# A second buffer for the projection weights of a gated delta-rule layer

### Which function is being tuned?

```python
xn = layernorm(x) * ln_w + ln_b
q, k, v = (xn @ W.T).reshape(Bs, Ts, 16, 64)          # for Wq, Wk, Wv of 1024 x 128
alpha = sigmoid(xn @ Wa.T + ba)                        # 1024 x 128
aR = sigmoid(xn @ WaR.T + baR)                         # 1024 x 128
beta, gamma = sigmoid(xn @ Wb.T + bb), sigmoid(xn @ Wg.T + bg)
def step(S, R):                                        # over the 256 tokens, per head, 64 x 64 states
    kn = k_t / max(norm(k_t), 1e-12)
    r = clip(v_t - S.T @ kn, -1, 1)
    S = a_t[:, None] * S
    S = S + b_t * outer(kn, v_t - kn @ S)
    R = aR_t[:, None] * R
    R = R + g_t * outer(kn, r - kn @ R)
    o = S.T @ q_t + R.T @ q_t
attn = o.reshape(Bs, Ts, 1024) @ Wo.T + xn_in
```

### What was edited?

`wt` becomes a ring of two tiles; group g uses tile g % 2. The load of group g + 1 is asked for in the middle of group g (SyncE's step k with k % 16 = 8) and waits only until the v projections of group g - 1 are done. The dynamic DMA scratch, whose room the second tile takes, is set to 8192 bytes.

```diff
-        wt = sb("wt", WCOLS)
+        wts = ring("wt", 2, WCOLS)
...
-            def load_weights(n):
-                need(sp, "v_ps", n)
-                sp.dma_start(wt[:, :], win[(n // B) * P:(n // B + 1) * P, :]).then_inc(s["w_loaded"], 16)
+            def load_weights(g):
+                need(sp, "v_ps", (g - 1) * B)
+                sp.dma_start(wts[g % 2][:, :], win[g * P:(g + 1) * P, :]).then_inc(s["w_loaded"], 16)
...
-                if on(k + 4) and (k + 4) % B == 0:
-                    load_weights(k + 4)
+                if on(k) and k % B == B // 2 and k // B + 1 < QD:
+                    load_weights(k // B + 1)
...
-            def wcol(kind, p):
-                return wt[:, kind * 256 + p * P:kind * 256 + (p + 1) * P]
+            def wcol(n, kind, p):
+                return wts[n // B % 2][:, kind * 256 + p * P:kind * 256 + (p + 1) * P]
...
-                    ins = pe.matmul(PA0[:, p * T:(p + 1) * T], wcol(1, p), xh(n), start=True, stop=True)
+                    ins = pe.matmul(PA0[:, p * T:(p + 1) * T], wcol(n, 1, p), xh(n), start=True, stop=True)
...
-                        ins = pe.matmul(PA1[hd[h], c * P:(c + 1) * P], xh(n)[:, c * C:(c + 1) * C], wt[:, 4 * 256 + h * P:4 * 256 + (h + 1) * P],
+                        ins = pe.matmul(PA1[hd[h], c * P:(c + 1) * P], xh(n)[:, c * C:(c + 1) * C], wts[n // B % 2][:, 4 * 256 + h * P:4 * 256 + (h + 1) * P],
...
-    nc = _bacc.Bacc("TRN2", target_bir_lowering=False, num_devices=1)
+    nc = _bacc.Bacc("TRN2", target_bir_lowering=False, num_devices=1, dynamic_dma_scratch_size=8192)
```

More of the change, by code:

```diff
@@ L504, in project_kq @@
                 for p in range(2):
-                    ins = pe.matmul(PA0[:, p * T:(p + 1) * T], wcol(1, p), xh(n), start=True, stop=True)
+                    ins = pe.matmul(PA0[:, p * T:(p + 1) * T], wcol(n, 1, p), xh(n), start=True, stop=True)
                 ins.then_inc(s["k_ps"], 1)
                 for p in range(2):
-                    ins = pe.matmul(PA1[:, p * T:(p + 1) * T], wcol(0, p), xh(n), start=True, stop=True)
+                    ins = pe.matmul(PA1[:, p * T:(p + 1) * T], wcol(n, 0, p), xh(n), start=True, stop=True)
                 ins.then_inc(s["q_ps"], 1)
@@ L517, in project_a @@
                 for p in range(2):
-                    ins = pe.matmul(PA1[:, p * T:(p + 1) * T], wcol(2, p), xh(n), start=True, stop=True)
+                    ins = pe.matmul(PA1[:, p * T:(p + 1) * T], wcol(n, 2, p), xh(n), start=True, stop=True)
                 ins.then_inc(s["a_ps"], 1)
@@ L536, in project_r @@
                 for p in range(2):
-                    ins = pe.matmul(PA1[:, p * T:(p + 1) * T], wcol(3, p), xh(n), start=True, stop=True)
+                    ins = pe.matmul(PA1[:, p * T:(p + 1) * T], wcol(n, 3, p), xh(n), start=True, stop=True)
                 ins.then_inc(s["r_ps"], 1)
```

### Where does the old version spend its time?

How to read it: one execution, slowest core, us unless ns; L and a number is a source line. 1 busy time by engine, 2 the same in 40 slices (tenths; PEclk the granted TensorE clock), 3 DMA queues, 4 the chain that set the end, 5 groups by cost and what they waited for, 6 DMA issues and landing times.

```text
span 2271.3 us, 114185 instructions
## 1 busy us (share of the span) xinstructions
PE 2199.6 (97%) x49472; PEld 1842.3 (81%) x49472; DVE 1716.1 (76%) x3728; ACT 1045.6 (46%) x2137; POOL 1149.9 (51%) x2384
## 2 busy tenths in 40 slices
PE   8999987799999999999999999999999999999998
PEld 3454545688888888888888888888888888888887
DVE  5501015588888888888888888888888888888874
ACT  3333245355555455555555454545554555555520
POOL 0010004566665665566666566666666666666541
PEclk9999898699999999999999999999999999999988
DMA  3000000222222322222222222222223233333321
GB/s 95 0 1 0 22 0 17 69 68 68 68 68 66 81 55 63 67 68 68 68 68 68 73 68 70 68 63 68 68 68 80 68 70 73 72 73 73 72 67 33
DMA packets 336175, 134.90 MB, mean 59 GB/s; under 512 B 285504, under 2 KB 324544, under 8 KB 335680
## 3 DMA queue, kind: packets, MB, share of 16 engines
q1 hardware_dynamic: 334480, 125.24, 23.3%
q10 hardware_dynamic: 1200, 2.36, 0.3%
HBM read 66.69 MB, written 60.82 MB: 56 GB/s over the span
## 4 chain that ended last, share of the span: by engine, by line
PE 94%; DMA 2%; DVE 1%; issue 1%; POOL 1%; ACT 1%; SPq 0%; POOLq 0%; DVEq 0%; ACTq 0%
PE bank L571 12%; PE bank L596 5%; PE bank L587 5%; PE bank L419 4%; PE bank L432 4%; PE bank L617 3%; PE bank L608 3%; PE bank L505 3%; PE bank L673 3%; PE bank L641 3%; PE bank L732 3%; PE bank L518 3%; PE bank L537 3%; PE bank L528 3%; PE bank L661 3%; PE bank L548 3%
## 5 line engine op out<-in xcount | busy, mean ns | idle before, releaser
L1207 POOL TENSOR_TENSOR lane_t<-lane_n,lane_x 128x15 f32<-128x15 f32 (+7 forms) x960 | 289.9, 302 | 335.9 <-DMA lane_n<-n_dram 265.7
L571 PE MATMUL bank<-kq,Kt 64*64 64x96 f32 x8192 | 357.8, 232 | 5.7 <-DVE AS L978 4.2
L1210 POOL TENSOR_TENSOR lane_x<-lane_x,lane_t 128x15 f32<-128x15 f32 (+7 forms) x960 | 312.3, 325 | 75.2
L571 PEld LDWEIGHTS bank<-kq,Kt 64*64 64x64 f32 x8192 | 311.9, 135 | 10.8 <-issue 10.5
L1164 POOL TENSOR_TENSOR dk<-cum 128x512 f32<-128x512 f32 x64 | 69.7, 1088 | 294.7 <-DVE cum L927 294.7
L1401 ACT ACTIVATE kend<-Kt,ek 128x64 f32<-128x64 f32 x768 | 189.5, 336 | 0.0
L1357 ACT ACTIVATE dk<-ea,small 128x512 f32<-128x512 f32 x128 | 92.5, 722 | 202.2 <-DVE ea L913 109.2
L1181 POOL TENSOR_TENSOR KQF<-efull,kn 128x768 f32<-128x768 f32 x64 | 133.2, 2081 | 83.7 <-ACT efull L1379 83.6
L927 DVE TENSOR_TENSOR_SCAN cum<-rst,dk 128x512 f32<-128x512 f32 x128 | 155.4, 1214 | 2.4 <-ACT dk L1357 2.4
L978 DVE COPY_PREDICATED AS<-cst,bank 128x384 f32<-128x384 int32 x256 | 141.0, 576 | 9.5 <-PE bank L571 9.4
L869 DVE TENSOR_TENSOR dn<-bank,s3b 128x512 f32<-128x512 f32 x8 | 5.5, 692 | 174.7 <-PE bank L444 170.7
(11 more groups left out here) (163 smaller groups left out, 5994.0 us busy)
## 6 DMA issues: line engine op xcount, KB each, us to landing
k_dram<-kend SPq DMA_DIRECT2D x64, 384.0 KB, 3.0
kend_in<-k_dram SPq DMA_DIRECT2D x256, 96.0 KB, 2.4
XF<-x_dram SPq DMA_DIRECT2D x256, 64.0 KB, 2.4
lane_n<-n_dram SPq DMA_DIRECT2D x128, 124.0 KB, 3.1
x_dram<-lane_x SPq DMA_DIRECT2D x128, 124.0 KB, 2.4
n_dram<-AS SPq DMA_DIRECT2D x256, 32.0 KB, 2.0
n_dram<-AR SPq DMA_DIRECT2D x256, 32.0 KB, 1.7
wt<-in_win SPq DMA_DIRECT2D x4, 640.0 KB, 4.3
```

What stands on the lines that cost most here:

```text
L571: ins = pe.matmul(v3(dst[hd[h], o:o + kinds * C], kinds)[:, :, i * SUB:(i + 1) * SUB], Kt[hd[h], m * 96 + i * SUB:m * 96 + i * SUB + C], r ...
L1207: pool.tensor_tensor(tv, lane_n[:, m * SUB + m + 1:m * SUB + BASE].unsqueeze(2).to_broadcast([L, rows, m + 1]), xv[:, m, 0:m + 1].unsqueez ...
L1210: pool.tensor_tensor(xv[:, m + 1:, 0:m + 1], xv[:, m + 1:, 0:m + 1], tv, ALU.subtract).then_inc(s["lane_step"], 1)
```

### How fast was the old version?

| what | value |
|---|---|
| time, median of 3 runs | 2261.76 us (2261.47 to 2265.93) |
| profiled execution, its own time | 2273.47 us |
| its span | 2271.3 us |
| TensorE busy with matmuls | 2199.6 us (97%) |
| VectorE, ScalarE, GpSimd busy | 76%, 46%, 51% |
| share of TensorE in the chain that ended last | 94% |
| transfers asked for by instructions | q1 and q10, both hardware_dynamic: 127.6 MB |

### What was predicted before the run?

The prediction took TensorE to be the bound in the attention, with 94% of the chain. Waits of 7.5 us plus 1.5 us of slow restarts gave 9.0 us saved, so 2253 us, range 2248 to 2260 us.

### What happened to the run time?

The kernel needs nearly the same time, 0.44% less.

The kernel after takes 0.9956 of the time before, with a 95% interval of 0.9940 to 0.9972 (19 runs of each). On the 2261.76 us that stand ahead of the prediction this is 2251.8 us (2248.2 to 2255.4), or 10.0 us less (6.3 to 13.6). The medians of the 19 runs are 2256.82 and 2265.93 us.

The account below looks back on a forecast made before the run.

Parts of the forecast that it names:

- TensorE is the bound, so its wait is worth its full length: In the attention, TensorE's three waits for reloaded weights, 7.5 us in all, should go whole and shorten the kernel.
- The weights are asked for some eight quads earlier: At the three weight reloads, the load is asked for some eight quads earlier, so TensorE's waits go whole.
- About 0.5 us more lost by a slow restart at each reload: At the k projection behind each wait: 2.07 us against 1.55 us for the equal q matmuls; 1.5 us for three.
- SyncE's own wait frees nothing: SyncE loses its 7.3 us wait for the v projection, but waits 751.5 us for GpSimd, so nothing is freed.
- The early transfer may cost up to some us by delaying the small ones: Mid-group, the 640 KB load runs ahead of the inverses' small transfers; part of 4.5 us delay, three times.
- strongest way to a slower kernel: Inverses' transfers late by 4.53 us at three loads: 13.6 us lost against 9.0 saved, 2266 us; chance of slower 0.05.
- The scratch costs nothing: The smaller DMA scratch should cost nothing, as only hardware queues carry data in the profile.

### Why was the prediction right?

The main cause of the gain is the end of TensorE's three waits for the projection weights. They made 7.5 us of the trace before and have no row after; the kernel became 10.0 us faster (ratio 0.9956, 0.9940 to 0.9972). The forecast was 2253 us, 8.8 us less than before, from a sum of 7.5 us of waits and 1.5 us for a slow restart behind them.

**TensorE is the bound, so its wait is worth its full length: right.** Before, from 455 us on, the wait for the weights was the only one of TensorE over 2 us in all. With both tiles and the smaller scratch, but the load asked for only when the v projections of the old group are done, as in the kernel before, it came back (6.8 us) and the gain was gone (ratio 0.9995, 0.9972 to 1.0019). So it is the earlier ask that counts; the second tile only allows it. With 15 reloads of a single tile in place of 3, the kernel took 1.0156 of the time before (1.0113 to 1.0199); in its trace, from the q projection of quad 5 to that of quad 62, each reload cost 3.55 us, 2.7 us of it the wait.

**The weights are asked for some eight quads earlier: it was four, which changed nothing.** A quad is one sequence and four heads; TensorE projects 64 of them in a row, with new weights every 16. In the kernel after, the third load was asked for at 1580.5 us and the v projection ended at 1698.04 us; these 117.5 us are about four quads of 28.6 us. The load landed at most 4.8 us after it was asked for, so the waits went whole all the same.

**About 0.5 us more lost by a slow restart at each reload: the mechanism was right, the term was too small.** The prediction compared the k projection right behind the wait (2.07 us) with the q projection after it (1.55 us) and took the second as normal. Both were slow: in the kernel after they take 1.06 and 0.86 us, so these two alone lost 1.7 us. The granted clock told it: a mean of 0.94 over 30 us around each reload against 1.00 after, a loss of 1.8 us. The clock fell to its lower level (1.2 of 2.4 GHz) around the moment at which TensorE resumed after a wait of 2.2 to 2.8 us. From the q projection of quad 5 to that of quad 62, a stretch that holds all three reloads, TensorE's busy time with the same matmuls was 1629.95 us before and 1624.66 us after. So in these two traces the term was 5.3 us, where the prediction had 1.5 us.

The clock does not fall every time: it fell at 3 of 3 reloads in the profile before, at 1 of 3 with two tiles and the old moment of the ask, and at 7 of 14 with 15 reloads. An estimate from these 11 of 20 is 11 / 20 x 1.7 = 0.9 us a reload, or 2.8 us for three, and the sum becomes 7.5 + 2.8 = 10.3 us, against the 10.0 us measured. With 7.5 + 5.3 = 12.8 us, as in the one profile before (of an execution of 2273.47 us, above the median of 2265.93 us), it would have been too large. That the sum of 9.0 us came so near is therefore partly luck: it took a fall of the clock at less than a third of its price, but one at every reload.

With the wait filled by matmuls on constants the clock fell at none of 14 reloads, and a reload cost 2.6 us in place of 3.55 us; so it is TensorE's idleness that brings the lower clock. The Trainium skill, page "TensorE: Matmul & The Clock Gate", section on the clock gate, says that the half clock is the state of an idle array and that activity releases it; the filled and unfilled reloads agree, with 0 falls of 14 against 7 of 14.

**SyncE's own wait frees nothing: right.** SyncE asks for all transfers in the order of its program. Its 7.3 us of waiting for the v projection went, and its wait for GpSimd stayed at 750.0 us (751.5 us before). Between quads 5 and 62 TensorE waits for no transfer but the weights before, and for none after, so SyncE's time had nothing to give there.

**The early transfer may cost up to some us by delaying the small ones: not seen.** TensorE's wait for the inverses went from 1.7 to 2.1 us, and none of it lies between quads 5 and 62. With 14 early loads in place of 3 between these quads the work there grew by 5.2 us, 0.5 us a load, which would make 1.4 us for three. The prediction's strongest way to a slower kernel, that the small transfers come late by 4.53 us at each load and TensorE waits for all of it, fell by this. That the loads cost anything is not shown (ratio of that kernel to before 0.9988, 0.9959 to 1.0016).

**The scratch costs nothing: right, within what can be measured.** With the scratch at 8192 bytes and the old moment of the ask the ratio was 0.9995. The Trainium skill, page "SBUF — State Buffer", section on SBUF's size, says that the scratch holds the ring of software-generated descriptors; the profile's data all move on hardware queues, so the trace agrees as far as it goes.

**What stays open.** What decides whether the clock falls after a given wait isn't settled: all four waits of 2.8 us and more brought it, and 7 of the 16 of 2.1 to 2.7 us. Nor is it known why the two traces differ where no weights are loaded: after is 3.9 us shorter ahead of quad 5 and 2.0 us longer behind quad 62.

### What carries over to other kernels?

Where one engine is busy almost without a break, as TensorE is here, a wait of that engine in the trace was worth its full length, however small its share: 7.5 us of 2271.3 us could be forecast and found. A second buffer gave nothing until the transfer was also asked for earlier. If it is TensorE that waits, look at the granted clock behind the wait too, and compare its first matmuls with the same ones far from any wait, not with their neighbours. To test a gain of half a per cent, repeat its cause (15 reloads for 3) and measure between two like events of the trace instead of from end to end.

### What did the runs show of the hardware?

Waits of TensorE of some 2.5 us (7.5 us in three, 6.8 us in three, 37.7 us in 14) brought its lower clock about half the time (11 of 20). Three matmuls on constants in the wait were enough to hold the clock at 1.00 at 14 of 14 reloads, though about 1 us of idle time was left.

Much of the scatter between runs of one kernel goes with the granted clock. Of the 19 runs of the kernel after, the five with a mean clock of 0.986 took 2246.2 to 2252.0 us, and the five with 0.977 to 0.979 took 2256.8 to 2264.7 us. It arises in part where the change doesn't act: from 240 to 310 us the mean clock was 0.88 in the profile before and 0.95 in the one after, and 3.9 of the 16.0 us between the two spans had arisen before quad 5. Why the clock differed there is not shown.
